# A two-way packed score matmul in bfloat16 parts becomes a four-way packed one in float32r parts, issued as one block of eight a step

## The chip, the cores and the metric

One core of a Trainium2 chip runs the kernel. The metric is the device time of one execution in microseconds. Engines are named as in the profile: PE is the TensorE matmul, PEld its weight load, DVE is VectorE, ACT is ScalarE, POOL is GpSimd, and SP is the engine that issues most DMAs.

## The reference

The input x is 16 sequences of 512 rows of 128 values. Every row is layer-normalised to xn, and the result is x + attention(xn) + experts(xn), all in float32.

```python
qkv = (xn @ Wqkv + bqkv).reshape(B, L, 3, H, Hd)        # H = 16 heads of Hd = 8
q, k = apply_rope(q, k)
scores = jnp.einsum('bhqd,bhkd->bhqk', q, k) / math.sqrt(Hd)
probs = jax.nn.softmax(scores, axis=-1)
out = jnp.einsum('bhqk,bhkd->bhqd', probs, v)
attention = out.transpose(0, 2, 1, 3).reshape(B, L, D) @ Wout + bout
```

The experts: a router picks 32 rows of each sequence for each of 16 experts, each expert applies a gated two-layer network of width 256 to its rows, and the weighted results are added back to the rows they came from.

## The kernel before

**Stages.** Rows 0 to 157 us of the profile are a first phase (layer norm, router, the first projections, the top-32 search). Then comes the main loop: 16 sequences (`b`) of 16 steps (`s`). A step takes four heads and one block of 128 keys.

**A step.** For each of four heads j, PE issues two score matmuls. `score_for_max` (L536) works 12 steps ahead (`LEAD`) and has queries down the partitions, so that DVE can take the row maximum with one `tensor_reduce` of 128x512 (L845, `maximum`). `score_for_exp` (L549) has keys down the partitions and contains the negated maximum as two additional rows of the contraction (`STACK_ROWS`), so that ACT can take the exponential directly (L787). `times_v` (L561) multiplies the exponentials of the step two before with v, four heads in four column groups of the array. At most one `task` follows a step: a projection of q, k or v for a later sequence, a transpose of maxima ("c0", "c1"), the experts' transpose ("xe"), gate, value and output products, or the attention's output projection. `TASK_AT` says which; steps 0, 8 and 15 have none.

**Precision.** q and k are split by POOL (`split_qk`) into three bfloat16 parts, and six products of parts are stacked along the contraction: 48 rows, plus 2 for the maximum. Two such stacks lie in the two halves of the partitions (`HALF = 64`), and `head` and `score_tile` pick the half. PE's order in a step is, with M for a score for the maximum and E for one for the exponential:

```
M0 E0 M1 E1 | times_v | M2 E2 M3 E3 | task
```

**Buffers and order.** PSUM has three banks for M (`SM`) and three for E (`ST`), one for `times_v` and one (`misc`) for all tasks. So these two waits stand ahead of the matmuls on PE, which issues in this order and no other:

```python
after(pe, max_done, n - 2)     # M number n: the maximum of M number n - 3 is taken
after(pe, exp_done, m - 2)     # E number m: the exponential of E number m - 3 is taken
```

DVE takes maxima in order; the part of a task that is DVE's ("gated" L943, hT L947, the low part of the maximum L850) stands behind the next step's first maximum, and ACT's part of it behind the next step's first exponential.

**DMAs.** SP stores the parts to `stack_dram` (`store_parts`), loads them as stacks (`fill_stacks`), and moves the transposed maxima into the two last rows of each stack (`move_cmax`, four DMAs for each half of a sequence). The rows of ones in `k_stack` come from a DMA at the start (`set_one_rows`).

Of the kernel before, what the change touches and what calls it, by code (L numbers as in the profile page):

```python
# [7 lines left out]
F32 = mybir.dt.float32  # L8
BF16 = mybir.dt.bfloat16
I32 = mybir.dt.int32  # L10
# [15 lines left out]
Q_PARTS = (0, 1, 2, 0, 1, 0)  # L26
K_PARTS = (0, 0, 0, 1, 1, 2)
SCORE_ROWS = 8 * len(Q_PARTS)
STACK_ROWS = SCORE_ROWS + 2
HALF = 64  # L30
# [8 lines left out]
SPLIT_STEPS = 10  # L39
# [52 lines left out]
def attention_and_experts(nc, x, Wqkv, bqkv, Wout, bout, rw1, rw2, w1, w2, w3, table, fill, out):  # L92
# [12 lines left out]
    stack_dram = nc.dram_tensor("stack_dram", (2, 2, 6, P, S), BF16).ap()  # L105
# [3 lines left out]
    with ExitStack() as ctx:  # L109
# [57 lines left out]
        rest = sb("rest", [P, 2, S])  # L167
# [37 lines left out]
        fill_in = sem("fill_in")  # L205
# [90 lines left out]
        def _(sp):  # L296
# [29 lines left out]
            def store_parts(b):  # L326

                if b >= 2:
                    sp.wait_ge(stacks_in[(b - 2) % SLOTS], 4 * DMA * ((b - 2) // SLOTS + 1))
                for n in range(2):  # L330
                    sp.wait_ge(split_step, SPLIT_STEPS * b + SPLIT_STEPS - 1 + n)
                    at = 0
                    for part, c in enumerate((3, 2, 1)):
                        src = split[:, n, 0:c] if n == 0 else split[:, n, part:part + 1].broadcast_to([P, c, S])
                        sp.dma_start(stack_dram[b % 2, n, at:at + c].rearrange("c q s -> q c s"), src
                                     ).then_inc(split_out, DMA)
                        at += c

            def fill_stacks(b):

                slot = b % SLOTS
                sp.wait_ge(split_out, 6 * DMA * (b + 1))
                if b >= SLOTS:
                    sp.wait_ge(st_done, 64 * (b - SLOTS + 1))
                for n, stack in enumerate((q_stack, k_stack)):
                    for r in range(2):
                        sp.dma_start(
                            stack[HALF * r:HALF * r + SCORE_ROWS, slot].rearrange("p a s -> p (a s)"),
                            stack_dram[b % 2, n].rearrange("c (d r a) s -> r (c d) (a s)", r=2, a=8)[r]
                        ).then_inc(stacks_in[slot], DMA)  # L350
# [5 lines left out]
            def set_one_rows():  # L356

                for r in range(2):
                    sp.dma_start(
                        k_stack[HALF * r + SCORE_ROWS:HALF * r + STACK_ROWS].rearrange("p c a s -> p c (a s)"),  # L360
                        fill[1:3, 0:HEADS // 2 * S].rearrange("p (c n) -> p c n", c=1
                                                              ).broadcast_to([2, SLOTS, HEADS // 2 * S])
                    ).then_inc(fill_in, DMA)

            set_one_rows()
# [36 lines left out]
            def move_cmax(chunk, no):  # L402
# [3 lines left out]
                for r in range(2):  # L406
                    for part in range(2):
                        row = HALF * r + SCORE_ROWS + part
                        sp.dma_start(
                            q_stack[row:row + 1, b % SLOTS, 4 * half:4 * half + 4, :].rearrange(  # L410
                                "p a (m q) -> p (a m) q", m=KB),
                            cmax[16 * r:16 * r + 16, chunk % 2, part, :]).then_inc(cmax_in[chunk % 2], DMA)
# [66 lines left out]
        def _(pe):  # L479
# [48 lines left out]
            def score_for_max(t, j):  # L528
# [3 lines left out]
                if n % 64 == 0:  # L532
                    pe.wait_ge(stacks_in[b % SLOTS], 4 * DMA * (b // SLOTS + 1))
                after(pe, max_done, n - 2)
                rows = slice(HALF * r, HALF * r + SCORE_ROWS)
# [3 lines left out]
            def score_for_exp(b, s, j):  # L539

                m = 64 * b + 4 * s + j
                if s % 8 == 0 and j == 0:
                    chunk = 2 * b + s // 8
                    pe.wait_ge(cmax_in[chunk % 2], 4 * DMA * (chunk // 2 + 1))
# [3 lines left out]
                rows = slice(HALF * r, HALF * r + STACK_ROWS)  # L548
# [98 lines left out]
            pe.wait_ge(fill_in, 2 * DMA)  # L647
            for b in range(B):
                for s in range(16):
                    step = 16 * b + s  # L650
                    for j in range(4):
# [3 lines left out]
                        if j == 1 and step >= 2:  # L655
# [8 lines left out]
        def _(act):  # L664
# [53 lines left out]
            def high_part(no, chunk):  # L718
                act.wait_ge(misc_done, no + 1)
                after(act, cmax_in[chunk % 2], 4 * DMA * (chunk // 2))  # L720
                nc.scalar.mul(cmax[:, chunk % 2, 0, :], misc[0:32, 0:P], -1.0).then_inc(chi_made, 1)
# [76 lines left out]
        def _(dve):  # L798
            nc.vector.memset(one[:], 1.0).then_inc(ones_set, 1)
# [40 lines left out]
            def maximum(t, j):  # L840
                n = 4 * t + j
                _, r, a, m, chunk = score_tile(t, j)
                at = 16 * r + 4 * (a % 4) + m
# [4 lines left out]
            def low_part(no, chunk):  # L848
                dve.wait_ge(chi_made, chunk + 1)
                nc.vector.scalar_tensor_tensor(cmax[:, chunk % 2, 1, :], misc[0:32, 0:P], -1.0,  # L850
# [112 lines left out]
        def _(pool):  # L963
# [21 lines left out]
            def route_body(b, par, u):  # L985
# [3 lines left out]
                for row, first, end in ((5, 0, 4), (6, 4, 7), (7, 7, SPLIT_STEPS)):  # L989
# [3 lines left out]
            def split_qk(b, first=0, end=SPLIT_STEPS):  # L993

                for at in range(first, end):
                    k, n = divmod(at, 2)
                    high, middle, low = (split[:, n, part, :] for part in range(3))
                    if k == 0:
                        pool.wait_ge(misc_free, qk_task(b, n) + 1)
                    else:  # L1000
                        pool.wait_ge(split_step, SPLIT_STEPS * b + at - 1)
                    if k == 0:
                        op = nc.gpsimd.tensor_tensor(full[:, n], raw[:, n], emb, ALU.mult)  # L1003
# [109 lines left out]
```

## Time and profile before

| | |
|---|---|
| time, median of 3 runs | 950.28 us (949.04 to 950.67) |
| the profiled execution | 954.89 us |
| its span, first to last instruction | 953.1 us |
| busy share: PE, DVE, ACT, POOL | 87%, 79%, 71%, 48% |
| granted TensorE clock, mean | 0.939 |
| DVE's first statistics begin | 3.60 us after the start of the span |
| from 200 to 830 us | granted clock 1.00, DMA engines busy 0.57 of the time |

Busy shares are of the whole span. Matmul ends in the profile are modelled, so spacing from one matmul's start to the next is what tells PE's pace.

### The profile page before, as it was taken

Reading aid. Unit: us, or ns where it says so; the run is one execution under the profiler, and the core shown is the slowest. Engines: PE = TensorE matmul, PEld = TensorE weight load, DVE = VectorE, ACT = ScalarE, POOL = GpSimd, SP = SyncE. Lnnn points to the kernel's source line nnn. Section 1 sums busy time; section 2 is a strip of 40 time slices with the busy share of each in tenths; the row PEclk is TensorE's granted clock in tenths of the full one; section 3 lists DMA queues with packets and bytes.
Section 4 is the critical chain, followed back from the end, with each engine's and each line's share of the span. In section 5 each row is a group of like instructions: output and inputs, shape, how many; then the busy total and the mean of one; then the engine's idle time right before and its main releaser. Section 6 shows DMA issues by size and latency. Waiting matters only on the chain.

```text
span 953.1 us, 14918 instructions
## 1 busy us (share of the span) xinstructions
PE 829.9 (87%) x5034; PEld 239.5 (25%) x5034; DVE 753.3 (79%) x1394; ACT 674.3 (71%) x1322; POOL 460.8 (48%) x443
## 2 busy tenths in 40 slices
PE   5766494999999999999999999999999999999870
PEld 2221010222223232322222322232223232323220
DVE  5435498898989898989898989898989898999400
ACT  1323103888888888888888888888888888888860
POOL 7977212436463636363636373727273637233232
PEclk9878555999999999999999999999999999999995
DMA  5598460435656565555555556565646464631222
GB/s 160 156 313 221 117 160 13 109 55 139 93 141 92 142 90 143 91 137 96 136 98 130 102 123 109 126 106 124 109 111 124 92 130 97 124 71 21 42 28 40
DMA packets 99869, 107.47 MB, mean 113 GB/s; under 512 B 18565, under 2 KB 84614, under 8 KB 96646
## 3 DMA queue, kind: packets, MB, share of 16 engines
q1 hardware_dynamic: 79570, 93.41, 40.4%
q0 software_dynamic: 19712, 12.59, 11.4%
q8 instruction: 40, 0.66, 0.3%
q10 hardware_dynamic: 512, 0.53, 0.2%
q14 instruction: 35, 0.29, 0.1%
HBM read 58.24 MB, written 51.90 MB: 116 GB/s over the span
## 4 chain that ended last, share of the span: by engine, by line
PE 59%; DVE 21%; ACT 6%; POOL 5%; issue 4%; DMA 3%; SPq 0%; POOLq 0%; ACTq 0%; DVEq 0%
PE psum L561 19%; DVE mx L845 16%; PE psum L536 14%; PE psum L549 6%; PE psum L635 6%; PE psum L514 4%; PE psum L641 4%; ACT probsT L787 4%; POOL probsT L981 3%; DVE gated L943 2%; PE psum L569 2%; PE psum L519 2%; ACT th L769 2%; DMA logits_dram<-lg 1%; POOL rstd L987 1%
## 5 line engine op out<-in xcount | busy, mean ns | idle before, releaser
L845 DVE TENSOR_REDUCE mx<-psum 128x1 f32<-128x512 f32 x1024 | 644.0, 682 | 73.0 <-PE psum L536 72.7
L787 ACT ACTIVATE probsT<-psum 128x512 f32<-128x512 f32 x1024 | 565.5, 600 | 130.0 <-PE psum L549 126.2
L536 PE MATMUL psum<-k_stack,q_stack 48*128 48x512 bf16 x1024 | 337.5, 396 | 24.3 <-DVE mx L845 20.2
L549 PE MATMUL psum<-q_stack,k_stack 50*128 50x512 bf16 x1024 | 318.8, 386 | 1.3 <-ACT probsT L787 1.2
L561 PE MATMUL psum<-probsT,v_ones 128*32 128x512 f32 x2048 | 273.6, 606 | 4.8 <-ACT oT L741 3.0
L536 PEld LDWEIGHTS psum<-k_stack,q_stack 48*128 48x128 bf16 x1024 | 70.3, 94 | 384.5 <-DVE mx L845 367.7
L1030 POOL DMA_INDIRECT out_dram<-ys,idx_all x64 | 101.4, 1584 | 19.2 <-issue 14.6
L1044 POOL TENSOR_TENSOR att_sum<-att,bout_bv 128x512 f32<-128x512 f32 x16 | 20.3, 1268 | 151.4 <-ACT att L746 151.4
L635 PE MATMUL psum<-xe,w 128*128 128x512 f32 x128 | 72.0, 645 | 5.6 <-DVE gated L943 3.4
L1018 POOL DMA_INDIRECT xg<-xn_rows,idx_all x64 | 62.5, 976 | 19.8 <-issue 19.8
L1040 POOL TENSOR_TENSOR onorm<-num,rden_all 128x512 f32<-128x512 f32 x16 | 20.3, 1271 | 106.8 <-DMA rden_all<-rden_dram 106.8
L549 PEld LDWEIGHTS psum<-q_stack,k_stack 50*128 50x128 bf16 x1024 | 66.4, 94 | 18.2 <-ACT probsT L787 15.3
L1024 POOL TENSOR_TENSOR ys<-y_raw,w_all 128x512 f32<-128x512 f32 x16 | 16.5, 1034 | 109.7 <-ACT y_raw L774 109.7
L561 PEld LDWEIGHTS psum<-probsT,v_ones 128*32 128x32 f32 x2048 | 41.7, 108 | 90.4 <-issue 84.0
L981 POOL TENSOR_SCALAR probsT<-probsT,mean,rstd 128x128 f32<-128x128 f32 x64 | 50.0, 793 | 1.7
L1003 POOL TENSOR_TENSOR full<-raw,consts 128x512 f32<-128x512 f32 x32 | 40.2, 1278 | 19.4 <-ACT raw L668 19.1
L514 PE MATMUL psum<-xT,wqk 128*128 128x512 f32 x60 | 36.6, 694 | 9.0 <-DMA xT<-xT_dram 8.3
L943 DVE SCALAR_TENSOR_TENSOR gated<-th,psum 128x512 f32<-128x512 f32 x32 | 22.0, 688 | 25.7 <-ACT th L769 25.7
L741 ACT COPY oT<-psum 128x512 f32<-128x512 f32 x64 | 38.0, 593 | 1.2 <-PE psum L561 1.2
L641 PE MATMUL psum<-w_sb,hT 128*128 128x128 f32 x256 | 37.1, 288 | 0.0
L1008 POOL TENSOR_TENSOR rest<-full,split 128x512 f32<-128x512 f32 x32 | 36.2, 1147 | 0.0
L1012 POOL TENSOR_TENSOR split<-rest,split 128x512 bf16<-128x512 f32 x32 | 36.2, 1147 | 0.0
(91 smaller groups left out, 559.3 us busy)
## 6 DMA issues: line engine op xcount, KB each, us to landing
stack_dram<-split SPq DMA_DIRECT2D x32, 384.0 KB, 3.9
q_stack<-stack_dram SPq DMA_DIRECT2D x32, 384.0 KB, 6.1
k_stack<-stack_dram SPq DMA_DIRECT2D x32, 384.0 KB, 9.2
stack_dram<-split SPq DMA_DIRECT2D x32, 256.0 KB, 4.1
o_dram<-oT SPq DMA_DIRECT2D x256, 18.0 KB
probsT<-in_L_attn_x_dram SPq DMA_DIRECT2D x16, 256.0 KB, 3.3
xn_rows<-probsT SPq DMA_DIRECT2D x16, 256.0 KB, 3.4
xT_dram<-xT SPq DMA_DIRECT2D x16, 256.0 KB, 2.2
```

What stands on the lines that cost most here:

```text
L514: nc.tensor.matmul(misc, wqk[:, n, :], xT_of(b), start=True, stop=True).then_inc(misc_done, 1)
L536: nc.tensor.matmul(psum[:, SM[n % 3], :], q_stack[rows, b % SLOTS, a, m * P:(m + 1) * P], k_stack[rows, b % SLOTS, a, :], start=True, stop ...
L549: nc.tensor.matmul(psum[:, ST[m % 3], :], k_stack[rows, b % SLOTS, a, i * P:(i + 1) * P], q_stack[rows, b % SLOTS, a, :], start=True, stop ...
L561: last = nc.tensor.matmul(psum[32 * j:32 * j + 32, PV, :], v_ones[:, b % 2, i, head(g, j)[2], :], probsT[:, 4 * (step % 3) + j, :], start= ...
L635: nc.tensor.matmul(misc, w12[:, par, n, f * P:(f + 1) * P], xe[:], start=True, stop=True).then_inc(misc_done, 1)
L641: last = nc.tensor.matmul(misc[:, t * P:(t + 1) * P], hT[:, f, t * P:(t + 1) * P], w3_sb[:, par, f, :], start=(f == 0), stop=(f == NF - 1))
L787: nc.scalar.activation(probsT[:, 4 * (step % 3) + j, :], psum[:, ST[m % 3], :], ACT.Exp, scale=SCALE).then_inc(exp_done, 1)
L845: nc.vector.tensor_reduce(mx[:, chunk % 2, at:at + 1], psum[:, SM[n % 3], :], AX_X, ALU.max).then_inc(max_done, 1)
L943: nc.vector.scalar_tensor_tensor(gated[:], th[:], 1.0, misc, ALU.add, ALU.mult).then_inc(misc_free, 1)
L981: last = nc.gpsimd.tensor_scalar(xn[:, u, t, :], xt[:, u, t, :], mean[:, par, t:t + 1], rstd[:, par, t:t + 1], ALU.subtract, ALU.mult)
L1018: nc.gpsimd.indirect_dma_start(xg[:, b % 2, t, :], None, xn_rows, bass.IndirectOffsetOnAxis(ap=idx_all[:, b * T + t:b * T + t + 1], axis=0 ...
L1030: nc.gpsimd.indirect_dma_start(out_rows, bass.IndirectOffsetOnAxis(ap=idx_all[:, b * T + t:b * T + t + 1], axis=0), ys[:, t, :], None, com ...
```

## The change

q and k are split into two float32r parts, and three products of parts are stacked: 24 rows, plus 2. Four stacks lie in the four quarters of the partitions. The parts, the stacks and the maxima's rows take four bytes a value where they took two. The order of a step becomes

```
M0 E0 M1 E1 M2 E2 M3 E3 | times_v | task
```

with M's quarters 2, 3, 0, 1 and E's quarters 0, 1, 2, 3. `split_qk` has six POOL instructions a sequence where it had ten, `store_parts` four DMAs where it had six, `fill_stacks` eight where it had four, and `move_cmax` eight where it had four. The ones come from a DVE memset of the whole `k_stack` (6144 values a partition) ahead of DVE's other work, and `set_one_rows` goes.

```diff
-SCORE_ROWS = 8 * len(Q_PARTS)
+PRODUCTS = 3
+SCORE_ROWS = HD * PRODUCTS
-HALF = 64
+QUARTER = 32
-SPLIT_STEPS = 10
+SPLIT_STEPS = 6
 def head(g, j):
-    r, a = j % 2, 2 * g + j // 2
-    return r, a, 8 * r + a
+    return j, g, 4 * j + g
 def score_tile(t, j):
-    b, g, i = t // 16, t % 16 // 4, t % 4
-    return b, 1 - j % 2, 2 * g + i // 2, 2 * (i % 2) + j // 2, t // 8
+    return t // 16, (j + 2) % 4, t % 16 // 4, t % 4, t // 8
...
-        q_stack = sb("q_stack", [P, SLOTS, HEADS // 2, S], BF16)
-        k_stack = sb("k_stack", [P, SLOTS, HEADS // 2, S], BF16)
+        q_stack = sb("q_stack", [P, SLOTS, HEADS // 4, S], F32R)
+        k_stack = sb("k_stack", [P, SLOTS, HEADS // 4, S], F32R)
-        split = sb("split", [P, 2, 3, S], BF16)
+        split = sb("split", [P, 2, 2, S])
-        cmax = sb("cmax", [32, 2, 2, P], BF16)
+        cmax = sb("cmax", [32, 2, 2, P])
...
                 for n, stack in enumerate((q_stack, k_stack)):
-                    for r in range(2):
+                    for r in range(4):
...
-                rows = slice(HALF * r, HALF * r + SCORE_ROWS)
+                rows = slice(QUARTER * r, QUARTER * r + SCORE_ROWS)
                 nc.tensor.matmul(psum[:, SM[n % 3], :], q_stack[rows, b % SLOTS, a, m * P:(m + 1) * P],
                                  k_stack[rows, b % SLOTS, a, :], start=True, stop=True).then_inc(sm_done, 1)
...
                         score_for_exp(b, s, j)
-                        if j == 1 and step >= 2:
+                        if j == 3 and step >= 2:
                             times_v((step - 2) // 16, (step - 2) % 16 // 4, (step - 2) % 4)
...
-            nc.vector.memset(one[:], 1.0).then_inc(ones_set, 1)
+            nc.vector.memset(one[:], 1.0)
+            nc.vector.memset(k_stack[:].bitcast(F32), 1.0).then_inc(ones_set, 1)
...
-                    elif k == 1:
-                        after(pool, split_out, 6 * DMA * b)
-                        op = nc.gpsimd.tensor_copy(high, full[:, n])
-                    elif k == 2:
-                        op = nc.gpsimd.tensor_tensor(rest[:, n], full[:, n], high, ALU.subtract)
-                    elif k == 3:
-                        op = nc.gpsimd.tensor_copy(middle, rest[:, n])
-                    else:
-                        op = nc.gpsimd.tensor_tensor(low, rest[:, n], middle, ALU.subtract)
+                    elif k == 1:
+                        pool.wait_ge(split_step, SPLIT_STEPS * b + at - 1)
+                        after(pool, split_out, 4 * DMA * b)
+                        op = nc.gpsimd.tensor_copy(high.bitcast(F32R), full[:, n])
+                    else:
+                        pool.wait_ge(split_step, SPLIT_STEPS * b + at - 1)
+                        op = nc.gpsimd.tensor_tensor(low.bitcast(F32R), full[:, n], high, ALU.subtract)
```

## Rows read from the trace of the kernel before

**Rows 1.** The page's chain that ended last: shares of the span by line.

```profile
PE psum L561 19%; DVE mx L845 16%; PE psum L536 14%; PE psum L549 6%; PE psum L635 6%; PE psum L514 4%; PE psum L641 4%; ACT probsT L787 4%; POOL probsT L981 3%; DVE gated L943 2%; PE psum L569 2%; PE psum L519 2%; ACT th L769 2%; DMA logits_dram<-lg 1%; POOL rstd L987 1%
```

**Rows 2.** Groups by line and shape: busy us, mean ns; idle before, releasers.

```profile
L845 DVE TENSOR_REDUCE mx<-psum 128x1 f32<-128x512 f32 x1024 | 644.0, 682 | 73.0 <-PE psum L536 72.7
...
L536 PE MATMUL psum<-k_stack,q_stack 48*128 48x512 bf16 x1024 | 337.5, 396 | 24.3 <-DVE mx L845 20.2 <-ACT probsT L787 2.2
...
L561 PE MATMUL psum<-probsT,v_ones 128*32 128x512 f32 x2048 | 273.6, 606 | 4.8 <-ACT oT L741 3.0 <-ACT probsT L787 0.2
...
L536 PEld LDWEIGHTS psum<-k_stack,q_stack 48*128 48x128 bf16 x1024 | 70.3, 94 | 384.5 <-DVE mx L845 367.7 <-issue 2.6
...
L635 PEld LDWEIGHTS psum<-xe,w 128*128 128x128 f32 x128 | 19.0, 188 | 34.3 <-DVE gated L943 21.0 <-issue 13.2
```

**Rows 3.** The chain in time, start and us: the same place, sequences 1 and 14.

```profile
206.63 2.48 DVE mx L845 x4
...
830.67 2.48 DVE mx L845 x4
```

**Rows 4.** Timeline of PE, start and us, part of a step with a task.

```profile
482.24 0.60 PE L549 MATMUL psum<-q_stack,k_stack 50*128 50x512 bf16 x2
...
482.78 1.16 PE L569 MATMUL psum<-wo,onorm 128*128 128x128 f32 x8
483.87 0.39 PE L536 MATMUL psum<-k_stack,q_stack 48*128 48x512 bf16 x1
...
484.40 1.07 PE L561 MATMUL psum<-probsT,v_ones 128*32 128x512 f32 x8
```

**Rows 5.** Timeline of PE where no task lies between two steps.

```profile
446.22 0.60 PE L549 MATMUL psum<-q_stack,k_stack 50*128 50x512 bf16 x2
446.45 0.59 PE L536 MATMUL psum<-k_stack,q_stack 48*128 48x512 bf16 x2
...
447.39 0.39 PE L536 MATMUL psum<-k_stack,q_stack 48*128 48x512 bf16 x1 [0.34 <-DVE mx L845]
...
447.71 1.06 PE L561 MATMUL psum<-probsT,v_ones 128*32 128x512 f32 x8
448.71 0.39 PE L536 MATMUL psum<-k_stack,q_stack 48*128 48x512 bf16 x1
```

**Rows 6.** Timeline of DVE: maxima from the same moment, and a gate's product.

```profile
446.64 6.27 DVE L845 TENSOR_REDUCE mx<-psum 128x1 f32<-128x512 f32 x10 [0.25 <-PE psum L536]
...
469.48 0.69 DVE L943 SCALAR_TENSOR_TENSOR gated<-th,psum 128x512 f32<-128x512 f32 x1 [0.46 <-ACT th L769]
```

**Rows 7.** Timeline of PE: the two short kinds of task.

```profile
461.19 0.28 PE L526 MATMUL psum<-consts,mx 128*32 128x128 f32 x1
461.41 0.39 PE L536 MATMUL psum<-k_stack,q_stack 48*128 48x512 bf16 x1
...
463.75 0.66 PE L628 MATMUL psum<-consts,xg 128*128 128x128 f32 x4
```

**Rows 8.** Timeline of PE where the scores for maxima have just ended.

```profile
888.24 0.60 PE L549 MATMUL psum<-q_stack,k_stack 50*128 50x512 bf16 x2
...
889.35 0.39 PE L549 MATMUL psum<-q_stack,k_stack 50*128 50x512 bf16 x1 [0.28 <-ACT probsT L787]
889.66 1.06 PE L561 MATMUL psum<-probsT,v_ones 128*32 128x512 f32 x8
```

**Rows 9.** Groups by line: the split's cast and subtraction, POOL's memset.

```profile
L1008 POOL TENSOR_TENSOR rest<-full,split 128x512 f32<-128x512 f32 x32 | 36.2, 1147 | 0.0
...
L1006 POOL CAST split<-full 128x512 bf16<-128x512 f32 x32 | 18.6, 603 | 0.0
...
L1055 POOL MEMSET v_ones<- 128x1536 f32 x2 | 2.7, 1378 | 0.0
```

**Rows 10.** Timeline of SP: the four DMAs of the maxima.

```profile
463.58 2.48 SPq L409 DMA_DIRECT2D q_stack<-cmax  x4
```

**Rows 11.** DMA issues of the maxima: count, KB each, median us to landing.

```profile
q_stack<-cmax SPq DMA_DIRECT2D x128, 4.0 KB, 2.0
```

More of the change, by code:

```diff
@@ L9 @@
 BF16 = mybir.dt.bfloat16
+F32R = mybir.dt.float32r
 I32 = mybir.dt.int32
@@ L328, in store_parts @@
                 if b >= 2:
-                    sp.wait_ge(stacks_in[(b - 2) % SLOTS], 4 * DMA * ((b - 2) // SLOTS + 1))
+                    sp.wait_ge(stacks_in[(b - 2) % SLOTS], 8 * DMA * ((b - 2) // SLOTS + 1))
                 for n in range(2):
                     sp.wait_ge(split_step, SPLIT_STEPS * b + SPLIT_STEPS - 1 + n)
[L332 to L335, printed above, removed]
+                    high, low = split[:, n, 0:1], split[:, n, 1:2]
+                    if n == 0:
+                        sp.dma_start(stack_dram[b % 2, n, 0:2].rearrange("c q s -> q c s"),
+                                     high.broadcast_to([P, 2, S])).then_inc(split_out, DMA)
+                        sp.dma_start(stack_dram[b % 2, n, 2], low[:, 0]).then_inc(split_out, DMA)
+                    else:
+                        sp.dma_start(stack_dram[b % 2, n, 0:2].rearrange("c q s -> q c s"), split[:, n]
                                      ).then_inc(split_out, DMA)
-                        at += c
+                        sp.dma_start(stack_dram[b % 2, n, 2], high[:, 0]).then_inc(split_out, DMA)
             def fill_stacks(b):
                 slot = b % SLOTS
-                sp.wait_ge(split_out, 6 * DMA * (b + 1))
+                if b < SLOTS:
+                    sp.wait_ge(ones_set, 1)
+                sp.wait_ge(split_out, 4 * DMA * (b + 1))
                 if b >= SLOTS:
@@ L354, in first_rows @@
                 load_x(b + 4, u)
[L356 to L365, printed above, removed]
             phase1(first_rows, 0)
@@ L405, in move_cmax @@
                 sp.wait_ge(misc_free, no + 1)
-                for r in range(2):
+                for r in range(4):
                     for part in range(2):
-                        row = HALF * r + SCORE_ROWS + part
+                        row = QUARTER * r + SCORE_ROWS + part
                         sp.dma_start(
-                            q_stack[row:row + 1, b % SLOTS, 4 * half:4 * half + 4, :].rearrange(
-                                "p a (m q) -> p (a m) q", m=KB),
-                            cmax[16 * r:16 * r + 16, chunk % 2, part, :]).then_inc(cmax_in[chunk % 2], DMA)
+                            q_stack[row:row + 1, b % SLOTS, 2 * half:2 * half + 2, :].rearrange(
+                                "p a (m q) -> p (a m) q", m=KB).bitcast(F32),
+                            cmax[8 * r:8 * r + 8, chunk % 2, part, :]).then_inc(cmax_in[chunk % 2], DMA)
             def store_oT(b, par, g):
@@ L547, in score_for_exp @@
                 i = s % 4
-                rows = slice(HALF * r, HALF * r + STACK_ROWS)
+                rows = slice(QUARTER * r, QUARTER * r + STACK_ROWS)
                 nc.tensor.matmul(psum[:, ST[m % 3], :], k_stack[rows, b % SLOTS, a, i * P:(i + 1) * P],
@@ L842, in maximum @@
                 _, r, a, m, chunk = score_tile(t, j)
-                at = 16 * r + 4 * (a % 4) + m
+                at = 8 * r + 4 * (a % 2) + m
                 dve.wait_ge(sm_done, n + 1)
@@ L988, in route_body @@
                 layer_norm(b, par, u)
-                for row, first, end in ((5, 0, 4), (6, 4, 7), (7, 7, SPLIT_STEPS)):
+                for row, first, end in ((5, 0, 3), (6, 3, SPLIT_STEPS)):
                     if is_row(b, row):
```

26 lines of the change are left out of this document (10 added, 16 removed).

## The prediction

> **What bounds the kernel now.** I read the chain that ended last first, then the groups by line, then the chain in order of time, and then the timelines of PE and of DVE beside each other for one sequence. In the chain the reader is to see that no engine owns the kernel: the product with v has 19%, the maxima on DVE 16%, the scores for the maxima 14% [rows 1]. The groups say that DVE waits for PE (73 us ahead of the maxima, nearly all for L536), and that PE in its turn waits for DVE (20 us ahead of L536) [rows 2]. Which of the two rules depends on the step, and that is read from the timelines. The chain in time comes back to the same place from 206.63 to 830.67 us in 13 sequences [rows 3], so a sequence takes 624.04 / 13 = 48.0 us, 3.0 us a step.
>
> In a step with a long task PE is never idle. A half block of four scores begins at 482.24, the task at 482.78, the next half block at 483.87, the product with v at 484.40 [rows 4]; the product with v takes 1.00 us until scores can begin again (447.71 to 448.71) [rows 5]. So such a step is 0.54 + 1.09 + 0.53 + 1.00 = 3.16 us, all PE. Four maxima take 4 x 0.62 = 2.48 us (ten in 6.27) [rows 6], so there DVE waits for PE. In a step without a task PE would need 8 scores two abreast, 4 x 0.22 + 0.1, and 1.00, so 2.0 us, and DVE's 2.48 decides.
>
> The most telling rows are those of a step without a task, because there the code before already issues eight scores with nothing between them. The block begins at 446.22, the product with v at 447.71: 1.49 us, where two half blocks take 1.07 [rows 5]. The fourth M is issued at 447.39, 1.17 us after the block began, and what it waited for is a maximum: [0.34 <-DVE mx L845]. It needs the bank of the first M of this same block. That maximum could only start at 446.64 [rows 6], 0.42 after the block began, and took 0.68 [rows 2]; 0.42 + 0.68 + 0.07 = 1.17.
>
> **The change part by part: the block of eight.** This is the term that decides. Three banks serve four M, so M3 can't be issued before M0 of the same block has been computed and its maximum taken. Before, the product with v or the task lay between M1 and M3 and the wait was served behind it: a full block stood only where there was no task. Now every step pays it, as PE issues in order and the product with v and the task are queued behind M3. E3 waits likewise for the first exponential, but less: 889.35 - 888.24 = 1.11 us [rows 8].
>
> How many scores run side by side hardly matters for this. M0, E0, M1, E1 now lie in four quarters and M2, E2 follow; two abreast, as now, the six are issued by 0.45 us, and M3 still at 1.17. Price of a long step after: 1.17 to M3, 0.32 from there to the product with v (447.39 to 447.71), 1.00 for it, 1.09 for the task: 3.58 us against 3.16. DVE has 2.48 to do in that and idles. Where nothing is between, 1.49 + 1.00 = 2.49 us, as before, and DVE's 2.48 agrees.
>
> The 16 steps after: ten long (q, k, v, two gates, two values, o, y0, y1) at 3.58 = 35.8. The transpose of the experts' rows, 0.66 by its record: 1.49 + 1.00 + 0.66 = 3.15. Two transposes of maxima at 461.41 - 461.19 = 0.22 [rows 7]: 2 x 2.71 = 5.4. Three without a task at 2.49 = 7.5. Sum 51.8. To this come the steps in which DVE is late at the block's start. The gate's product on DVE waits for ACT's tanh: 0.42 + 0.62 + 0.46 = 1.5 us after the block began [rows 6], then 0.6 for it and 3 x 0.62, so DVE ends 4.0 into a step of 3.58, 0.4 into the next, which harms nothing yet. Step 8 has the hT product on DVE as well and no task: DVE needs 0.4 + 2.48 + 0.6 = 3.5 in a step of 2.5, so step 9's M0 is looked at 1.0 after its block began where 0.42 is the rule: +0.55. Behind step 4 (short task, and the reciprocal of the denominators) I estimate +0.15. Sum 52.5 us a sequence, 4.5 more than 48.0.
>
> **Over the kernel.** Sequences 1 to 13: 13 x 4.5 = 58.5. Sequence 0 lacks one long task and sequence 14 two, at 3.58 - 3.16 = 0.42 saved of the loss each: 4.1 and 3.7. The last sequence has no maxima after its fourth step: half blocks there have two E and about 0.32 us, so a long step before is about 0.32 + 1.00 + 0.32 + 1.09 = 2.73 by PE, and now the block costs 889.66 - 888.24 = 1.42 [rows 8], a step 3.51: 0.78 each for six long ones = 4.7. Before, part of it is held by ACT already, so I take 4. Sum 58.5 + 7.8 + 4 = 70 us.
>
> **float32r on PE.** The trace has no such matmul. The nearest rows: a bfloat16 one of 512 columns starts 0.22 after its forerunner (446.22 to 446.45, two abreast) [rows 5]. A float32 one has two records (2048 for 1024 heads' products [rows 2]), and eight records, four column groups side by side, fill 1.00 us [rows 5]: about 0.43 a record, 0.85 a matmul, four times bfloat16's. float32r lies between 0.22 and 0.85. Which of the two it is near, the rows don't settle; the split into records points to work on parts of a value, and here each value is one part that the kernel has rounded itself, so I take 0.22 and keep 0.43 and 0.85 as rivals. The Trainium skill, "FP8 and Floating Point Precision", section TensorE Precision Notes, has reduced-precision float32 read four bytes and cut them to 22 bits where true float32 takes four passes; by it the rate would be 0.22 and the sum stays.
>
> The weight load of a 128-column float32 tile has 188 ns where bfloat16 has 94 [rows 2]. If it is hidden as the others are (a task of float32 weights begins 0.32 us behind the last score's start, 482.78 against 482.24 + 0.22 [rows 4], and so does the product with v), it costs nothing; uncovered at the block's start and at M3 it costs 0.1 each, 0.2 x 256 = 51 us. I take nothing and keep 51 for the range.
>
> **The first phase.** The DVE memset of 6144 values stands ahead of the first statistics, which begin 3.6 us after the start (the table above). POOL's memset of 1536 took 1.38, so 5.5 at POOL's pace [rows 9]; DVE's reduction of 512 takes 0.62, so 7.4 at that; I take 6.5. The statistics come about 3.5 late, and POOL's chain of layer norms with them. Against this, the first split lies in the same POOL chain and loses two casts and two subtractions: 2 x 0.60 + 2 x 1.15 = 3.5 [rows 9]. Net 0, between -3.5 (memset hidden) and +2 (the worst pace, less the split). The Trainium skill, "VectorE: DVE Perf Modes", section Zero memsets can be issued as uint32 (trn2), gives one cycle per value whatever the type; no row here has such a memset on DVE.
>
> **What is costed at nothing.** The splits of later sequences save POOL 3.5 us each, and POOL is 48% busy and not waited for. Parts and stacks carry the same bytes (half the rows, twice the width). `fill_stacks` has four DMAs more and `store_parts` two less, about one sequence ahead of their use. `move_cmax` has a deadline: four issues take 2.48 us [rows 10], eight take 5.0, and the landing adds 2.0 [rows 11]. The first of them can start about 1.5 us into step 5, so the last lands at 8.5, and step 8's first E comes 3.3 + 3.6 + 3.6 = 10.5 after step 5's start. For the other half it is 8.5 against 3.6 + 3.6 + 2.5 = 9.7. It is covered by 2.0 and 1.2 us; queued behind it on SP are only stores of outputs. With that cover gone, each microsecond late costs up to 1 x 32 over the kernel, and E0 would be the instruction that waits. I keep up to 10 us of it for the range.
>
> Against the profiled execution: span 953.1 + 70 = 1023, and 954.9 + 70 = 1025 with what lies around it. The runs' median is 4.6 below that execution, so 950.3 + 70 = **1020 us**.
>
> **Rivals.**
> 1. *The weight loads come into the open.* For it: twice the load time, and at M3 PE has been waiting. Against it: the float32 weights of the tasks show no more delay than bfloat16. 1020 + 51 = 1071.
> 2. *float32r streams at half pace (0.43).* M0 is 0.21 later, so M3 at 1.38, and the last pair adds another 0.21: 0.42 x 256 = 107, so 1127. At float32's own pace 0.64 and 0.64 are added, 1.27 x 256 = 325: 1345. If the quarters don't run side by side at all, six scores take 1.3 before M3 and M3, E3 follow one by one: 0.34 x 256 = 87, so 1107.
> 3. *Faster: the four quarters give what they promise.* Were eight scores four abreast to take 2 x 0.22 + 0.1 = 0.54, a long step would be 0.54 + 1.00 + 1.09 = 2.63, and DVE's 2.48 plus its task parts would be the bound of the sequence at about 45: 15 x 3 = 45 us off, 905. It decides from the point where M3 need not wait for M0's maximum, so where DVE is behind anyway in most steps. The rows speak against it: a full block with DVE waiting shows 1.49. The rule that speaks for it is the Trainium skill's "TensorE: Matmul & The Clock Gate", section Part 3: Packing small matmuls, by which four row tiles of 32 gave 3.07 times the pace; the trace shows two abreast and no four, and the page "TensorEngine Tiling (Array Packing)", section PSUM Bottleneck, adds that emptying PSUM is not sped up, with which [rows 5] agree.
> 4. *No change,* if product and task end so much closer together (one change of tiling fewer a step, about 0.1) and the wait at M3 is only half of what I say. 950.
>
> **How the numbers follow.** The forecast has 0.72; alone, its range is 1000 to 1045. Rival 1 has 0.10, rival 2 0.11 in all (half pace 0.06), rival 3 0.05, rival 4 0.02. The range of 998 to 1080 takes in the forecast's own (a wait at M3 0.08 us shorter in each step is 20 us) and rival 1 with late maxima, and leaves out rivals 2 to 4, 0.18. Faster by over 0.2% (which is about what a measurement of this kernel can tell from no change) 0.06, within it 0.01, slower 0.93.
>
> **What would show it.** In the profile after: in each long step the fourth L536 starts about 1.17 us behind the block's start with DVE mx as its releaser, and the product with v 0.3 behind it; a sequence takes 52.5 us; DVE's idle time ahead of the maxima rises from 73 us to about 140; float32r matmuls start 0.22 apart or closer; the maxima's rows arrive ahead of E0. Wrong would make me: M3 without a wait, a start-to-start of float32r matmuls above 0.25, or a product with v that begins more than 0.4 behind M3.

## The result and the profile after

The changed kernel takes 1103.88 us, median of 4 runs (1096.94 to 1107.26), the kernel before 950.11 on the same chip (4 runs): a ratio of 1.1611, with a 95% interval of 1.1551 to 1.167. That is 154 us slower. Slower was forecast, but 70 us of it, and the range ended at 1080.

The page's chain that ended last, of the changed kernel, answers to [rows 1]:

```profile
DVE mx L836 22%; PE psum L552 22%; PE psum L527 19%; PE psum L626 6%; POOL probsT L972 4%; PE psum L505 4%; PE psum L632 3%; PE psum L510 2%; PE psum L540 1%; PE psum L560 1%; POOL rstd L978 1%; DMA logits_dram<-lg 1%; PE psum L619 1%; DVE hT L938 1%; DVE rden L847 1%
```

L836 is the maximum, L527 the score for it, L552 the product with v. The maxima have gone from 16% to 22%, and they alternate with the scores: neither engine hides the other. The groups, in answer to [rows 2] (busy us, mean ns of one, idle time before and its releasers):

```profile
L836 DVE TENSOR_REDUCE mx<-psum 128x1 f32<-128x512 f32 x1024 | 640.5, 681 | 201.6 <-PE psum L527 198.0
...
L527 PE MATMUL psum<-k_stack,q_stack 24*128 24x512 f32 x1024 | 359.4, 508 | 115.6 <-DVE mx L836 112.4
...
L527 PEld LDWEIGHTS psum<-k_stack,q_stack 24*128 24x128 f32 x1024 | 144.2, 193 | 382.9 <-DVE mx L836 355.3 <-issue 16.9
```

DVE does the same work and idles 202 us where it idled 73. PE waits 112 us for maxima where it waited 20. The matmul's record has grown from 396 to 508 ns and the weight load's from 94 to 193. float32r shows as f32 in PE's rows.

The chain in time, in answer to [rows 3], one sequence apart:

```profile
588.04 2.40 DVE mx L836 x4
...
643.25 2.40 DVE mx L836 x4
```

A sequence at the upper clock takes 55.2 us, where 48.0 was the rule and 52.5 the forecast. PE's timeline of a long step, in answer to [rows 4] and [rows 5]:

```profile
592.97 0.49 PE L527 MATMUL psum<-k_stack,q_stack 24*128 24x512 f32 x1
...
593.31 0.40 PE L527 MATMUL psum<-k_stack,q_stack 24*128 24x512 f32 x1
594.24 0.49 PE L527 MATMUL psum<-k_stack,q_stack 24*128 24x512 f32 x1 [0.54 <-DVE mx L836]
...
594.67 1.06 PE L552 MATMUL psum<-probsT,v_ones 128*32 128x512 f32 x8
595.66 1.12 PE L626 MATMUL psum<-xe,w 128*128 128x512 f32 x2
596.72 0.49 PE L527 MATMUL psum<-k_stack,q_stack 24*128 24x512 f32 x1
```

The block begins at 592.97, the third score is issued at 593.31, and then PE stands still for 0.54 us with the maximum as releaser: the fourth score starts 1.27 us behind the block's start. From there to the product with v it is 0.43. Forecast were 1.17 and 0.32, and more than 0.4 between the last two was one of the forecast's own signs of being wrong. The weight load of that fourth score waits for the maximum too, so nothing hides it:

```profile
594.24 0.18 PEld L527 LDWEIGHTS psum<-k_stack,q_stack 24*128 24x128 f32 x1 [0.98 <-DVE mx L836]
```

So the block costs 1.70 us instead of 1.49, and the step 3.75 instead of 3.58. DVE's timeline of that block, in answer to [rows 6]:

```profile
593.50 0.69 DVE L836 TENSOR_REDUCE mx<-psum 128x1 f32<-128x512 f32 x1 [1.28 <-PE psum L527]
```

The first maximum starts 0.53 us behind the block's start where it was 0.42. So the first score's result is late by 0.11, and the last pair is longer by 0.11.

The last new thing is the clock. Two stretches of the main loop (us; then busy time and count of PE, PEld, DVE, ACT, POOL, the granted clock, the DMA share, GB/s):

```profile
365.00:379.00 14.00, 11.84 (x93) 5.69 (x89) 10.54 (x18) 9.46 (x21) 3.47 (x3) 1.00 0.46 80
379.00:393.00 14.00, 12.88 (x58) 3.23 (x50) 8.20 (x14) 8.10 (x16) 11.57 (x10) 0.57 0.34 46
```

The second stretch has 58 matmul records where the first has 93, at a granted clock of 0.57: for most of it PE has the lower of its two levels, 1.2 GHz instead of 2.4 (a half-clock stretch, below). From 200 to 930 us the mean granted clock was 1.00 before and is 0.97 now. Laid out by the first product with v of each sequence, the first fifteen sequences take 852.2 us; at 55.2 each they would take 828. So the lower clock costs 24 us there.

### The profile page after: what moved, and what is told of

Read it like the earlier page. It is cut to its first block, busy times and chain, and to the rows that moved or that the text cites. A ratio compares the mean times of both kernels' runs of the same rounds, so it can differ in the third digit from the quotient of the medians.

```text
span 1103.7 us, 15015 instructions
## 1 busy us (share of the span) xinstructions
PE 886.4 (80%) x5034; PEld 319.1 (29%) x5034; DVE 757.1 (69%) x1395; ACT 669.9 (61%) x1322; POOL 411.5 (37%) x379
## 4 chain that ended last, share of the span: by engine, by line
PE 60%; DVE 25%; POOL 6%; issue 4%; DMA 2%; ACT 1%; SPq 0%; POOLq 0%; ACTq 0%; DVEq 0%
DVE mx L836 22%; PE psum L552 22%; PE psum L527 19%; PE psum L626 6%; POOL probsT L972 4%; PE psum L505 4%; PE psum L632 3%; PE psum L510 2%; PE psum L540 1%; PE psum L560 1%; POOL rstd L978 1%; DMA logits_dram<-lg 1%; PE psum L619 1%; DVE hT L938 1%; DVE rden L847 1%
## 5 line engine op out<-in xcount | busy, mean ns | idle before, releaser
L836 DVE TENSOR_REDUCE mx<-psum 128x1 f32<-128x512 f32 x1024 | 640.5, 681 | 201.6 <-PE psum L527 198.0
L777 ACT ACTIVATE probsT<-psum 128x512 f32<-128x512 f32 x1024 | 550.1, 604 | 265.6 <-PE psum L540 265.4
L527 PE MATMUL psum<-k_stack,q_stack 24*128 24x512 f32 x1024 | 359.4, 508 | 115.6 <-DVE mx L836 112.4
L540 PE MATMUL psum<-q_stack,k_stack 26*128 26x512 f32 x1024 | 347.1, 500 | 7.5 <-ACT probsT L777 7.5
L552 PE MATMUL psum<-probsT,v_ones 128*32 128x512 f32 x2048 | 291.5, 644 | 0.0
L527 PEld LDWEIGHTS psum<-k_stack,q_stack 24*128 24x128 f32 x1024 | 144.2, 193 | 382.9 <-DVE mx L836 355.3
L540 PEld LDWEIGHTS psum<-q_stack,k_stack 26*128 26x128 f32 x1024 | 137.5, 190 | 20.6 <-ACT probsT L777 14.8
L552 PEld LDWEIGHTS psum<-probsT,v_ones 128*32 128x32 f32 x2048 | 41.4, 110 | 67.1 <-issue 46.3
L505 PE MATMUL psum<-xT,wqk 128*128 128x512 f32 x60 | 42.3, 794 | 9.6 <-DMA xT<-xT_dram 8.8
L632 PEld LDWEIGHTS psum<-w_sb,hT 128*128 128x128 f32 x256 | 32.3, 198 | 28.5 <-issue 28.5
L998 POOL TENSOR_TENSOR split<-full,split 128x512 fp32r<-128x512 f32 x32 | 39.9, 1266 | 0.0
```

Source lines behind the costliest of these rows:

```text
L505: nc.tensor.matmul(misc, wqk[:, n, :], xT_of(b), start=True, stop=True).then_inc(misc_done, 1)
L527: nc.tensor.matmul(psum[:, SM[n % 3], :], q_stack[rows, b % SLOTS, a, m * P:(m + 1) * P], k_stack[rows, b % SLOTS, a, :], start=True, stop ...
L540: nc.tensor.matmul(psum[:, ST[m % 3], :], k_stack[rows, b % SLOTS, a, i * P:(i + 1) * P], q_stack[rows, b % SLOTS, a, :], start=True, stop ...
L552: last = nc.tensor.matmul(psum[32 * j:32 * j + 32, PV, :], v_ones[:, b % 2, i, head(g, j)[2], :], probsT[:, 4 * (step % 3) + j, :], start= ...
L632: last = nc.tensor.matmul(misc[:, t * P:(t + 1) * P], hT[:, f, t * P:(t + 1) * P], w3_sb[:, par, f, :], start=(f == 0), stop=(f == NF - 1))
L777: nc.scalar.activation(probsT[:, 4 * (step % 3) + j, :], psum[:, ST[m % 3], :], ACT.Exp, scale=SCALE).then_inc(exp_done, 1)
```

## The experiments

Every kernel was timed beside the kernel before, whose median was then 951.3 to 952.4 us. Two kernels (experiments 4 and 7) were executed once only, for their profile.

**1. The order alone.** In the kernel before:

```diff
-                        if j == 1 and step >= 2:
+                        if j == 3 and step >= 2:
```

> The kernel before with one thing changed: the product with v stands behind the fourth pair of scores, so that all eight scores of a step are one block; bfloat16 parts in halves stay. Theory 1 (the block's fourth score must wait for the maximum of its first, because three banks serve four): the fourth L536 starts 1.17 us behind the block's start, the block costs 1.49 us, a sequence 52 to 53 us where it was 48.0, time 1010 to 1025 us. Rival (the order is harmless, and what the change costs is float32r itself): 48 us a sequence, 945 to 955 us.

Measured: 1014.28 us (1013.01 to 1014.45), ratio 1.0661, interval 1.0643 to 1.0679. Its PE timeline:

```profile
603.31 0.39 PE L536 MATMUL psum<-k_stack,q_stack 48*128 48x512 bf16 x1
...
604.49 0.39 PE L536 MATMUL psum<-k_stack,q_stack 48*128 48x512 bf16 x1 [0.35 <-DVE mx L845]
...
604.80 1.06 PE L561 MATMUL psum<-probsT,v_ones 128*32 128x512 f32 x8
```

and the weight load of its fourth score:

```profile
604.48 0.09 PEld L536 LDWEIGHTS psum<-k_stack,q_stack 48*128 48x128 bf16 x1 [0.84 <-DVE mx L845]
```

1.18 us to the fourth score, 0.35 of them idle, 1.49 for the block, 52.15 us a sequence, and the upper clock throughout the main loop (1.00 from 200 to 930 us). With no float32r and no quarters in it, one line costs 63 us. This is the term that the forecast stood on, shown by itself.

**2. The change without the order.** In the changed kernel the same line back to `j == 1`.

> The changed kernel with the product with v back between the second and the third pair of scores; float32r parts in quarters stay. Theory 1: wherever a task or the product lies between pairs the wait for the maximum is gone, a half block of four scores in four quarters takes 0.43 us instead of 0.54, a long step 0.43 + 1.00 + 0.43 + 1.09 = 2.95 us; steps without a task keep a block of eight of 1.70; about 46.5 us a sequence, 920 to 940 us, so faster than the kernel before. Rival (float32r costs it): most of the loss stays, over 1040 us.

Measured: 980.97 us (970.35 to 988.19; the longer an execution, the lower its granted clock, 0.940 in the shortest and 0.914 in the longest). Even the shortest is 19 us above the kernel before. Theory 1 is right that most of the loss goes, and wrong that it turns into a gain: 48.5 us a sequence where I expected 46.5. Half blocks do take 0.43 us. What ate the rest is seen in its PE timeline:

```profile
507.83 1.06 PE L552 MATMUL psum<-probsT,v_ones 128*32 128x512 f32 x8 [0.27 <-ACT oT L731]
...
519.66 1.06 PE L552 MATMUL psum<-probsT,v_ones 128*32 128x512 f32 x8 [0.22 <-ACT oT L731]
...
527.20 0.50 PE L527 MATMUL psum<-k_stack,q_stack 24*128 24x512 f32 x1
528.17 0.49 PE L527 MATMUL psum<-k_stack,q_stack 24*128 24x512 f32 x1 [0.46 <-DVE mx L836]
...
550.05 0.49 PE L540 MATMUL psum<-q_stack,k_stack 26*128 26x512 f32 x1 [0.46 <-DMA q_stack<-cmax]
```

A faster PE runs into waits: for ACT's copy of a group's product (0.2 to 0.3 us four times a sequence, 16.2 us in all where the kernel before has 3.0), for maxima where hT's product also stands in DVE's queue (0.46, and 0.39 in the kernel before), and for the maxima's rows, whose DMAs are eight now (1.0 us in all, twice). At its start and end it also has half-clock stretches (the first sequence 51.1 us).

**3. The change without float32r.** Two bfloat16 parts in the same quarters and order, so only 16 bits of each value are kept (`stack_dram` and the casts change with them):

```diff
-        q_stack = sb("q_stack", [P, SLOTS, HEADS // 4, S], F32R)
-        k_stack = sb("k_stack", [P, SLOTS, HEADS // 4, S], F32R)
-        split = sb("split", [P, 2, 2, S])
-        cmax = sb("cmax", [32, 2, 2, P])
+        q_stack = sb("q_stack", [P, SLOTS, HEADS // 4, S], BF16)
+        k_stack = sb("k_stack", [P, SLOTS, HEADS // 4, S], BF16)
+        split = sb("split", [P, 2, 2, S], BF16)
+        cmax = sb("cmax", [32, 2, 2, P], BF16)
...
```

> The changed kernel with the same order and the same quarters, but the parts, the stacks and the maxima's rows in bfloat16: two bfloat16 parts, so 16 bits of each value are kept instead of more, same count of matmuls and DMAs, half the bytes. Theory 1 with float32r as a surcharge of 0.11 us on the first score's result and 0.11 on the last pair: the block falls from 1.70 to 1.49 us, a sequence from 55.2 to 52 to 53 us, time 1010 to 1040 us (the upper end if the TensorE clock still falls now and then). Rival (float32r is the whole loss): 950 us.

Measured: 1034.13 us (1019.35, at a granted clock of 0.941, to 1041.04, at 0.915). A sequence at the upper clock takes 52.1 us, as in experiment 1: four abreast instead of two gives nothing in a block that waits. float32r is thus 55.2 - 52.1 = 3.1 us a sequence. PE waits longer ahead of the fourth score than in experiment 1, 0.56 us instead of 0.35:

```profile
600.39 0.38 PE L527 MATMUL psum<-k_stack,q_stack 24*128 24x512 bf16 x1 [0.56 <-DVE mx L836]
```

The profiled execution, of 1029.13 us, is 16 us above that of experiment 1. 15 of them lie in two sequences with half-clock stretches, the first (62.9 us) and the thirteenth (56.2).

**4. The matmuls by themselves.** Behind the last product with v, groups without any wait, such as:

```diff
+            for i in range(36):
+                rows = slice(QUARTER * (i % 4), QUARTER * (i % 4) + SCORE_ROWS)
+                nc.tensor.matmul(psum[0:128, i % 4, 0:512], q_stack[rows, 0, 0, 0:128], k_stack[rows, 0, 0, 0:512], start=True, stop=True)
```

> The changed kernel with 152 more matmuls without waits behind the last product with v, in groups by source line: float32r in four quarters, in one quarter, in one quarter with 32 weight columns, in one quarter with 256 moving columns, again four quarters, two quarters; then bfloat16 in one, four and two; then float32 in one. Start to start at the full clock: if the weight load of float32r isn't hidden behind the stream of the same quarter, 0.33 us in one quarter, about 0.24 with 32 weight columns, 0.22 with 256 moving columns, and bfloat16 0.22; if instead float32r streams slower, 0.33 stays with 32 weight columns and 256 moving ones take 0.165. In four quarters a quarter of the one-quarter spacing if four run side by side, half of it if two do. float32: 0.85 a matmul.

Measured (one execution, the added work included in its 1137.68 us): both theories fall. Its PE timeline, the first group in four quarters, the second in one:

```profile
1075.55 2.35 PE L653 MATMUL psum<-k_stack,q_stack 24*128 24x512 f32 x36
1077.74 2.88 PE L656 MATMUL psum<-k_stack,q_stack 24*128 24x512 f32 x12
1080.46 4.81 PE L659 MATMUL psum<-k_stack,q_stack 24*32 24x512 f32 x12
```

36 in 2.19 us are 0.061 each, so four do run side by side; 12 in one quarter in 2.72 us are 0.227 each, close to bfloat16's 0.22 of [rows 5]. In an unbroken stream float32r has no surcharge, its weight loads are hidden. And the clock fell in the middle of this dense work, at about 1081 us (1.00 from 1075.5 to 1080.5, 0.51 from 1080.5 to 1121.0), so the groups behind it say nothing at the full clock. The changed kernel has no such work and the lower clock too from 1081 to 1090 us (0.50), with PE idle there. So the dense work did not hold the clock; that it brought it down is not shown.

**5. The third score issued twice.** One more 24-row matmul in PE's idle time:

```diff
+                for h in range(2 if j == 2 and n >= 64 else 1):
+                    last = nc.tensor.matmul(psum[:, SM[n % 3], :], q_stack[rows, b % SLOTS, a, m * P:(m + 1) * P],
+                                            k_stack[rows, b % SLOTS, a, :], start=True, stop=True)
+                last.then_inc(sm_done, 1)
```

> The changed kernel with every third score for the maximum issued twice in a row, into the same bank: one more 24-row matmul in the idle time ahead of the fourth. The block does not grow under any theory (0.33 us more in a wait of 0.55). Theory A (the TensorE clock falls because PE idles in the block): no stretch at half clock in the main loop, every sequence 55.2 us, 1070 to 1080 us. Rival B (the clock falls although PE is kept busy, because a 24-row matmul in a quarter doesn't hold it, as the dense 24-row matmuls run alone suggest, in which the clock fell): stretches at half clock remain, 1095 to 1110 us.

Measured: 1074.98 us (1071.62 to 1089.35), ratio 1.127, interval 1.1247 to 1.1293, so 29 us below the changed kernel with more work in it. Sequences are 55.2 us as before, and the wait ahead of the fourth score is down to 0.31 us. Four of the six executions have a granted clock of 0.940 to 0.945, the two longest 0.925 and 0.929 (the changed kernel: 0.902 to 0.913). The profiled one, the longest, still has one half-clock stretch in the main loop (sequences of 59.3 and 56.5 us).

**6. All 128 rows in the wait.** The same place, another shape:

```diff
+                if j == 2 and n >= 64:
+                    nc.tensor.matmul(psum[:, SM[n % 3], :], k_stack[:, b % SLOTS, a, 0:P],
+                                     k_stack[:, b % SLOTS, a, :], start=True, stop=True)
```

> The changed kernel with one more matmul a step, of all 128 rows of k_stack, ahead of the third score for the maximum and into its bank, which the score then overwrites. It costs two changes of tiling, but the fourth score waits for the first maximum anyway (0.55 us idle). Theory A and rival B alike expect no half-clock stretch if 128 rows hold the clock; B expects this one to hold it and the one with the third score twice not to. Block up to 0.2 longer if the switches don't fit into the wait; 55 to 58 us a sequence without a half-clock stretch; 1070 to 1110 us. If the clock falls here too, both are wrong.

Measured: 1076.87 us (1074.21 to 1083.0), ratio 1.1329, interval 1.1285 to 1.1373, 55.2 us a sequence, and no half-clock stretch in the main loop from the second sequence to the fifteenth; the fifteen take 828.2 us. From 200 to 930 us, with the columns as above:

```profile
200.00:930.00 730.00, 728.59 (x4257) 276.12 (x4256) 572.28 (x942) 526.51 (x1045) 277.83 (x234) 1.00 0.44 100
```

Rival B said that 24-row work would not help; it helped as much. So keeping PE busy in the block's wait holds the clock nearly always. But theory A isn't the whole either: experiment 1 idles 0.35 us in most blocks and never lost the clock in the main loop, and experiment 5, with 0.31, lost it once.

**7. The first score behind another tiling.** Ten pairs of a product with 32 columns and one score, in five forms:

```diff
+            for i in range(10):
+                nc.tensor.matmul(psum[0:32, 4, :], v_ones[:, 0, 0, 0, :], probsT[:, 0, :], start=True, stop=True)
+                nc.tensor.matmul(psum[0:128, 0, 0:512], q_stack[0:24, 0, 0, 0:128], k_stack[0:24, 0, 0, 0:512], start=True, stop=True)
```

> The changed kernel with five groups of ten pairs behind the last product with v: a float32 product of 128 rows and 32 columns, then one 24-row score of one form: float32r with 128 weight columns and 512 moving ones, float32r with 64 weight columns, float32r with 256 moving columns, bfloat16 with 128 and with 64 weight columns. The period of a pair tells what a score costs just behind a change of tiling, where its weight load cannot be hidden behind a stream. Theory (the surcharge of 0.11 us is the exposed weight load): float32r with 128 weight columns 0.1 longer a pair than bfloat16 with 128, with 64 weight columns about 0.05 shorter than with 128, with 256 moving columns 0.11 shorter. Rival (another cost of float32r per matmul or per switch): 64 weight columns change nothing.

Measured (one execution, the clock at its upper level throughout), PE's timeline, two neighbours of each form:

```profile
1081.06 0.50 PE L653 MATMUL psum<-k_stack,q_stack 24*128 24x512 f32 x1
...
1082.46 0.49 PE L653 MATMUL psum<-k_stack,q_stack 24*128 24x512 f32 x1
...
1093.57 0.44 PE L656 MATMUL psum<-k_stack,q_stack 24*64 24x512 f32 x1
...
1094.91 0.45 PE L656 MATMUL psum<-k_stack,q_stack 24*64 24x512 f32 x1
...
1106.92 0.38 PE L659 MATMUL psum<-k_stack,q_stack 24*128 24x256 f32 x1
...
1108.21 0.38 PE L659 MATMUL psum<-k_stack,q_stack 24*128 24x256 f32 x1
...
1119.79 0.38 PE L662 MATMUL psum<-k_stack,q_stack 24*128 24x512 bf16 x1
...
1121.08 0.39 PE L662 MATMUL psum<-k_stack,q_stack 24*128 24x512 bf16 x1
...
1132.74 0.40 PE L665 MATMUL psum<-k_stack,q_stack 24*64 24x512 bf16 x1
...
1134.05 0.40 PE L665 MATMUL psum<-k_stack,q_stack 24*64 24x512 bf16 x1
```

The periods are 1.40 us for float32r with 128 weight columns, 1.35 with 64, 1.29 with 128 and half the moving columns, 1.29 for bfloat16, 1.31 for bfloat16 with 64. The weight loads of the same groups (count, then ns: least, median, most):

```profile
L653 PEld LDWEIGHTS psum<-k_stack,q_stack x10: 181/181/181, 1076.9 to 1089.5; 24*128 24x128 f32 x10
...
L656 PEld LDWEIGHTS psum<-k_stack,q_stack x10: 127/128/128, 1090.9 to 1103.0; 24*64 24x64 f32 x10
...
L662 PEld LDWEIGHTS psum<-k_stack,q_stack x10: 90/91/91, 1117.2 to 1128.8; 24*128 24x128 bf16 x10
...
L665 PEld LDWEIGHTS psum<-k_stack,q_stack x10: 101/101/101, 1130.1 to 1141.9; 24*64 24x64 bf16 x10
```

The surcharge is 0.11, half of it goes with half the weight columns, and halving the moving ones takes 0.11 = 256 / 2.4 GHz, so the stream itself runs one column a cycle. The period follows the load: float32r's load loses 53 ns with half its columns and the pair 0.05 us, bfloat16's gains 10 ns and the pair 0.02. So the surcharge is the weight load, in the open behind a change of tiling. Why bfloat16's load is no shorter with 64 columns is not shown.

**8. The product back, and the copy earlier.** As experiment 2, and on ACT:

```diff
-                        if j == 3 and s % 4 == 1 and step >= 4:
+                        if j == 2 and s % 4 == 1 and step >= 4:
```

> As the kernel with the product with v back between the second and third pair, and ACT's copy of a finished group's product one score earlier in its order (behind the third exponential, not the fourth). Theory: PE's four waits a sequence for that copy (0.2 to 0.3 us each) go, 47.5 us a sequence instead of 48.5, so 15 us less than that kernel at the same clock: 955 to 970 us. Rival: the wait moves to ACT, which then holds the fourth exponential back: no gain, 970 to 985 us.

Measured: 963.88 us (951.54 to 967.77), ratio 1.0102, interval 1.0067 to 1.0137; 47.6 us a sequence, as expected. The wait for the copy is gone, but PE now waits 3.6 us in all, five times, for the maxima's rows. The longest of these waits is

```profile
399.61 0.78 PE L540 MATMUL psum<-q_stack,k_stack 26*128 26x512 f32 x1 [1.47 <-DMA q_stack<-cmax]
```

and the clock fell as it ended (1.00 from 389.0 to 399.5 us, 0.50 from 399.8 to 413.0). The fastest execution is the one with the highest granted clock (0.943), the slowest the one with the lowest (0.922).

**9. That ACT line alone, in the kernel before.**

> The kernel before with ACT's copy of a finished group's product one score earlier in its order, nothing else. The profile before has PE wait 3.0 us in all for that copy, most of it in the last sequence. Theory: 0.5 to 3 us less, 948 to 951 us, against a kernel before of 951. Rival: the copy now holds the fourth exponential back in four steps a sequence: same or up to 5 us more.

Measured: 946.3 us (946.12 to 947.2) against 952.37, ratio 0.9939, interval 0.9926 to 0.9953. 6 us less, more than the 3.0 us of waits for the copy, and below the range of both theories. A sequence takes 47.8 us instead of 48.0, so 3 us over the kernel; where the other 3 come from is not shown.

**10. bfloat16 in quarters, product back, copy earlier.** Experiments 3 and 8 together; 16 bits of each value are kept, where the kernel before keeps three bfloat16 parts.

> bfloat16 parts in quarters (two parts, so 16 bits of each value are kept), the product with v back between the second and third pair, ACT's copy one score earlier: the float32r kernel of the same order without float32r. Theory (float32r's exposed weight load is what the half blocks still pay): a half block 0.32 us instead of 0.43, a long step 2.73, a sequence 45.5 to 47 us instead of 47.6, and where the clock stays up 930 to 945 us; with a half-clock stretch now and then up to 960. Rival (DVE and ACT bound the sequence at 47.6 already): 950 to 965 us.

Measured: 908.85 us (908.1 to 911.05) against 952.37, ratio 0.9545, interval 0.9531 to 0.9559: 45.2 us a sequence, better than I expected. Its PE timeline, a half block and the product with v:

```profile
500.90 0.38 PE L527 MATMUL psum<-k_stack,q_stack 24*128 24x512 bf16 x1
...
501.22 1.07 PE L552 MATMUL psum<-probsT,v_ones 128*32 128x512 f32 x8
```

0.32 us for four scores four abreast, against 0.54 two abreast and 0.43 in float32r. It is faster than both kernels, and keeps less precision than they do.

## Why the prediction was wrong

**The block of eight: right.** The fourth score waits for the first maximum, with DVE as releaser, in nearly every step. By itself this costs 63 us (experiment 1), 52.15 us a sequence where the working says 52.5, and the 1014 us that result are what the forecast of 1020 amounts to. That the count abreast doesn't matter in such a block is right too (52.1 in halves and in quarters).

**"I take nothing and keep 51 for the range": the step that failed.** This is the term of the weight load. I reasoned that float32 weights of the tasks begin no later than bfloat16 ones, so a load twice as long would be hidden here too. It is hidden in an unbroken stream (experiment 4) and not at the block's start and at M3, where PE has changed its tiling or waited. There it is 0.11 us each, so rival 1 with 0.10 of the chance was the case: 3.1 us a sequence, 47 us over fifteen, and an estimated 3 more in the last. The mechanism stood in the text and was given the wrong chance. The row for it was 188 ns against 94 [rows 2]. The row against it was misread: the task's weight load of the kernel before starts with the task's own record at 482.78 [rows 4],

```profile
482.77 0.97 PEld L569 LDWEIGHTS psum<-wo,onorm 128*128 128x128 f32 x8 [0.42 <-issue]
```

so the 0.32 us ahead of it hold the bfloat16 load and the stream of the last score, and say nothing of the load of the task, which lies inside the 1.09 us behind. In the changed kernel the same spacing, from the last scores to the product with v, is 0.43. Rival 2 falls: the pace of float32r is 0.22 us for 512 columns, as taken. So the Trainium skill's "FP8 and Floating Point Precision", section TensorE Precision Notes, fits the rate that experiment 4 shows.

**The clock: no term at all.** Nothing in the working asked what 0.54 us of idle PE in nearly every step does to a clock that had been at its upper level throughout the loop. In the first fifteen sequences it fell for 10 to 20 us at a time. This costs 24 us there, and 27 between the medians of the changed kernel and experiment 6. The range ended at 1080 because it took in the weight loads and not this; with both it would have held 1104. With the order alone 63, the loads 50 and the clock 27, 140 of 154 us are accounted for. The rest lies at both ends. Against experiment 1, experiment 6 starts its first product with v 5.4 us later (167.1 against 161.7), its first sequence takes 58.1 us instead of 51.5 and its last, up to the last product with v, 48.6 instead of 41.7, of which 3 each are loads already counted. Experiment 6 has the lower clock until 176 us and again from 1016 to 1026 us, experiment 1 until 161 us and not in its last sequence; what the clock and what the loads have in these parts is not told apart.

**Rival 3 (faster)** needs M3 not to wait, and it waits in nearly every step. The pace that it counted on is real, though: four quarters side by side at 0.061 us a matmul (experiment 4). That agrees with the Trainium skill's "TensorE: Matmul & The Clock Gate", section Part 3: Packing small matmuls, in that row tiles overlap; here it is 3.7 times one quarter's pace. With the new order it gives nothing (experiment 3). With the old order, bfloat16's short loads, two parts instead of three and the early copy it is 908.85 us, 37 us below experiment 9, which has that copy too; how much of this is the packing is not told apart.

**Costed at nothing: right, up to the main loop.** The first maxima of the loop start at 114.62 us, before at 114.85. The memset took 5.18 us, less than the 6.5 taken, and the same with bfloat16 values in experiment 3:

```profile
2.12 5.18 DVE L790 MEMSET k_stack<- 128x6144 f32 x1 [1.27 <-issue]
```

The eight DMAs of the maxima's rows take 5.4 to 6.0 us to issue, and PE never waits for them in the changed kernel; it does in experiments 2 and 8, where the sequence is 7 us shorter. DVE's idle time is 202 us instead of the 140 forecast, by the same two terms.

**Not settled:** what makes the clock fall. The two kernels that lose it again and again are also those that wait longest ahead of the fourth score: 0.54 us in the changed kernel, 0.56 in experiment 3, against 0.35 in experiment 1, which keeps it, 0.31 in experiment 5, which lost it once in the profiled loop, and none in experiment 6. So the idle time goes with it, but from experiment 1 to 3 the rows of a score changed with the idle time, and no experiment parts the two. In experiment 8, with less idle time still, it fell once behind a single wait of 1.47 us. That 24-row matmuls alone hold the clock is not shown either (experiment 4).

## What to carry to other kernels

Before work is gathered into a longer block, count its buffers: with three banks for four results the block holds a full round trip through the engine that empties them, and the work that used to lie in between was what hid it. A weight load that is hidden in a stream is in the open behind each change of tiling and each wait, so its price is a matter of the order; and the spacing from one matmul to the next holds the open load of the first, not of the second. And where PE gains idle time in every step, give the range a term for the clock.

## What the runs showed of the hardware

- float32r: 512 columns in 0.227 us back to back in one quarter, 0.061 a matmul in four; weight load records of 193 ns in the mean for 128 columns, bfloat16's 94. Behind another tiling (experiment 7) they are 181 ns with 128 weight columns and 128 with 64, bfloat16's 91 and 101, and float32r costs 0.11 us more than bfloat16 with 128 columns.
- A DVE memset of 6144 values a partition took 5.18 us, 0.84 ns a value, in float32 and in bfloat16 (experiment 3).
- TensorE's granted clock went from its upper level to its lower in the middle of 24-row matmuls issued without gaps (experiment 4, at about 1081 us; the changed kernel has the lower level from 1081 us too, with PE idle). In the main loop it fell again and again with 0.54 to 0.56 us of idle PE in most steps, once with 0.31 (experiment 5), and not with 0.35 (experiment 1) or none (experiment 6).
- POOL's subtraction into float32r took 1266 ns where the one into bfloat16 took 1147; its cast 608 where it took 603.
